# Four seams of a language-model tower: a maximum over partitions on TensorE, and a new order of work at three other stage boundaries

**Profiler page.** One profiled execution on the slowest core, in us unless ns is written; L12 is line 12 of the kernel. 1 busy time (PEld: TensorE's weight loads), 2 busy tenths in 40 slices (PEclk: granted clock), 3 DMA queues, 4 the chain that ended last, 5 costly groups with the idle time before them and its releaser, 6 DMA issues.

```text
span 1414.5 us, 25745 instructions
## 1 busy us (share of the span) xinstructions
PE 1358.1 (96%) x8508; PEld 1236.8 (87%) x8509; DVE 1069.7 (76%) x2023; ACT 737.4 (52%) x1395; POOL 471.2 (33%) x436
## 2 busy tenths in 40 slices
PE   4899999999999999999999799999999999999996
PEld 4799999999999899999888687888888889999996
DVE  3678877887987888888688795778746368787785
ACT  2466556656765765674533384767743233333332
POOL 5623322332242252235248502343404502222222
PEclk9999999999999999999999899999999999999998
DMA  7412321321321322211023332000062587788874
GB/s 202 163 48 72 110 81 48 121 93 46 121 93 46 121 69 70 99 40 53 16 88 131 132 97 79 30 22 30 7 287 103 187 286 244 251 257 254 248 242 101
DMA packets 46982, 169.26 MB, mean 120 GB/s; under 512 B 7088, under 2 KB 27184, under 8 KB 38352
## 3 DMA queue, kind: packets, MB, share of 16 engines
q1 hardware_dynamic: 30624, 117.27, 22.8%
q0 software_dynamic: 16304, 51.28, 12.9%
HBM read 118.96 MB, written 41.17 MB: 113 GB/s over the span
## 4 chain that ended last, share of the span: by engine, by line
PE 89%; DVE 5%; ACT 3%; issue 1%; DMA 1%; POOL 1%; POOLq 0%; DVEq 0%; ACTq 0%
PE bank L753 25%; PE bank L754 24%; PE bank L755 24%; PE bank L934 4%; PE bank L899 2%; PE bank L1054 2%; PE bank L747 1%; PE bank L740 1%; PE bank L905 1%; PE bank L925 1%; ACT hTr L1155 1%; ACT hTh L1158 1%; DVE hTl L1541 1%; PE bank L706 1%; PE bank L1073 1%
## 5 line engine op out<-in xcount | busy, mean ns | idle before, releaser
L1541 DVE TENSOR_TENSOR hTl<-hTr,hTh 128x512 fp32r<-128x512 f32 x192 | 200.6, 1068 | 65.3 <-ACT hTh L1158 65.2
L753 PE MATMUL bank<-w2h,hTh 128*128 128x256 f32 x768 | 222.6, 290 | 6.6 <-DVE w2l L1541 6.0
L548 POOL TENSOR_TENSOR ares<-an,rows_mem 128x1024 f32<-128x1024 f32 x24 | 85.1, 3546 | 400.7 <-DVE an L1509 400.6
L754 PE MATMUL bank<-w2l,hTh 128*128 128x256 f32 x768 | 218.4, 284 | 0.0
L755 PE MATMUL bank<-w2h,hTl 128*128 128x256 f32 x768 | 218.4, 284 | 0.0
L1155 ACT ACTIVATE hTr<-bank,colv 128x512 f32<-128x512 f32 x192 | 131.8, 686 | 124.0 <-PE bank L755 121.8
L753 PEld LDWEIGHTS bank<-w2h,hTh 128*128 128x128 f32 x768 | 148.3, 193 | 7.1 <-DVE w2l L1541 6.2
L753 PE MATMUL bank<-aTh,w1h 128*128 128x512 f32 x384 | 150.1, 391 | 1.0 <-DVE aTl L1541 1.0
L754 PE MATMUL bank<-aTl,w1h 128*128 128x512 f32 x384 | 149.7, 390 | 0.0
L755 PE MATMUL bank<-aTh,w1l 128*128 128x512 f32 x384 | 149.6, 390 | 0.0
L754 PEld LDWEIGHTS bank<-w2l,hTh 128*128 128x128 f32 x768 | 148.5, 193 | 0.1
(11 more groups left out here) (283 smaller groups left out, 3702.0 us busy)
## 6 DMA issues: line engine op xcount, KB each, us to landing
lo<-wg_lo SPq DMA_DIRECT2D x38, 1408.0 KB, 5.7
px<-in_wgu POOLq DMA_DIRECT2D x22, 448.0 KB, 4.8
wg_hi<-ph POOLq DMA_DIRECT2D x22, 448.0 KB, 2.8
wg_lo<-pl POOLq DMA_DIRECT2D x22, 448.0 KB, 4.2
wgh<-wg_hi SPq DMA_DIRECT2D x7, 1408.0 KB, 14.4
w1r<-in_w1T SPq DMA_DIRECT2D x6, 1024.0 KB, 5.0
w2r<-in_w2T SPq DMA_DIRECT2D x6, 1024.0 KB, 4.9
slots_x<-zero POOLq DMA_DIRECT2D x40, 130.0 KB, 4.9
```

Source lines behind the costliest of these rows:

```text
L548: pool.tensor_tensor(ares[b][:], an[b][:], ln1row[:, 0, ds(l * D, D)].unsqueeze(1).to_broadcast([P, GT, D]), ALU.mult)\
L753: pe.matmul(dst, wh, xh, start=first, stop=False, skip_group_check=shared)
L754: pe.matmul(dst, wh, xl, start=False, stop=False, skip_group_check=shared)
L1541: dve.tensor_tensor(part, whole, high_part, ALU.subtract).then_inc(ok, 1)
```

**Starting point.**

| | before |
|---|---|
| median of 3 runs | 1416.31 us (1415.75 to 1417.15) |
| profiled execution, its own time | 1416.26 us |
| its span | 1414.5 us |
| granted TensorE clock, mean | 0.985 |
| TensorE busy | 1358.1 us, 96% |
| VectorE busy | 1069.7 us, 76% |
| ScalarE busy | 737.4 us, 52% |
| GpSimd busy | 471.2 us, 33% |
| chain that ended last, by engine | PE 89%, DVE 5%, ACT 3%, issue 1%, DMA 1%, POOL 1% |
| largest lines of the chain | L753 25%, L754 24%, L755 24% (the three products of a split product) |

**Reference program.**

```python
def softmax_kernel(data, P, is_query):
    dd = einsum('bhnd,md->bhnm', dn * data, P)
    diag = (sum(data * data, -1) * 0.5 * dn * dn)[..., None]
    mx = max(dd, axis=-1) if is_query else max(dd)      # keys: one maximum over everything
    return ratio * (exp(dd - diag - mx) + EPS)

def attention(x):                                       # x = layernorm(h), 2048 x 256
    q, k, v = x @ Wq, x @ Wk, x @ Wv                    # 16 heads of 64
    qp, kp = softmax_kernel(q, P, True), softmax_kernel(k, P, False)
    D_inv = 1 / einsum('bhnm,bhm->bhn', qp, kp.sum(-2))
    ctx = einsum('bhnm,bhne->bhme', kp, v)
    return einsum('bhme,bhnm,bhn->bhne', ctx, qp, D_inv) @ Wo + bo

def mixture(x):                                         # x = layernorm(h)
    out = expert(x, sg, su, sd)                         # silu(x @ g.T) * (x @ u.T) @ d.T
    scores, idx = top_k(softmax(x @ wr.T + rb), 2)
    w = scores / scores.sum(-1), spread over 7 experts
    return out + sum(w[:, e] * expert(x, rg[e], ru[e], rd[e]) for e in range(7))

h = tower(ids)
h = h + attention(layernorm(h))
h = h + mixture(layernorm(h))
```

**Modification.**

- Keys: GpSimd's reduction of `mx1` over partitions is dropped. TensorE turns the column into a row, VectorE takes its maximum, a product with a row of ones spreads it over the partitions, VectorE negates it; the sum of squares of the last key half now comes behind this.
- End of the tower: the normalisation of group 1 comes ahead of the low parts of the turned tokens, and its square root before the fourth copy of feature weights.
- End of the queries: the products of the last attended half come ahead of the logits; the eight logits calls stand together, with one transposition between them; the exponential of the router comes before the first shared silu; the routing steps on VectorE move ahead by about one shared product.
- First routed tiles: `lo[0]` is now the buffer over `hres` and `lo[1]` the one over the shared weights; the first low load is issued before the last shared gate is done, and the first down weights are split behind the first products.

```diff
--- before.py
+++ after.py
...
 AX = mybir.AxisListType
-RMAX = bass.bass_isa.ReduceOp.max
 ds = bass.ds
...
         lo0, wdh1 = beneath(("lo0", [P, GW]), ("wdh1", [P, FIC, D]))
-        lo = [lo0, lo1]
+        lo = [lo1, lo0]
         wshh = sb("wshh", [P, EW], F32R)
...
             sp.wait_ge(slots_ok, 1)
+            sp.wait_ge(init_in, 16 * (NG - 1))
+            low_load(0, 0)
             sp.wait_ge(sgu_done, FIC * NG)
-            low_load(0, 0)
             sp.dma_start(wdn[:, LATE[1]:LATE[2]], d["wdn"][:, LATE[1]:LATE[2]]).then_inc(wdn_in, 16)
-            sp.wait_ge(init_in, 16 * (NG - 1))
             low_load(1, 1)
...
-            pool.wait_ge(mx_step, 2)
-            pool.partition_all_reduce(mxa[:], mx1[:], P, RMAX).then_inc(mxa_ok, 1)
             pool.wait_ge(ctx_done, 3)
...
+            def maximum_over_partitions():
+
+                pe.wait_ge(mx_step, 2)
+                pe.wait_ge(sq_ok, 2 * NT + 1)
+                pe.wait_ge(kset, 3)
+                pe.transpose(bank[0][0:1, 0:P], mx1[:], ident[:]).then_inc(mxa_ok, 1)
+                pe.wait_ge(mx_step, 3)
+                pe.matmul(bank[0][:, P:P + 1], onesk[0:1, :], mxa[0:1, :], start=True, stop=True).then_inc(mxa_ok, 1)
+
+            maximum_over_partitions()
             pe.wait_ge(ta2_evac, 2 * NG)
...
             last = NT // 2 - 1
+            pe.wait_ge(qsq_ok, 2 * NT + 1)
+            turn_r(0)
             attended(last, 1)
             pe.wait_ge(qe_ok, 2 * NT - 1)
-            for p in (0, 1):
-                turn_r(p)
+            turn_r(1)
             turn_features(last, 2)
...
             turn_features(last, 3)
-            for p in (4, 5, 6):
+            for p in (4, 5):
                 turn_r(p)
+            attended(last, 3)
+            turn_r(6)
             pe.wait_ge(h2_ok, NT + 1)
...
                 logits(p)
-            attended(last, 3)
-            for p in (4, 5, 6):
+            turn_r(7)
+            for p in (4, 5, 6, 7):
                 logits(p)
...
             shared_gate(0)
-            turn_r(7)
             shared_gate(1)
-            pe.wait_ge(aw_in, 80)
-            logits(7)
             for n in range(2, FIC * NG):
                 shared_gate(n)
-                if n == 6:
+                if n == 5:
                     pe.wait_ge(io_ok, 4)
...
                 if last and u == 3:
-                    for i in range(4):
+                    for i in range(3):
                         features_weights(i)
+                    root_group(1)
+                    features_weights(3)
                     normed_turned(0)
                     normed_turned(1)
-                    root_group(1)
                 if last and u == 2:
...
-            act.wait_ge(mx_step, 3)
+            act.wait_ge(mx_step, 4)
             for t in range(NT):
...
             q_turned(last, 1)
+            tokens_turned(0)
             q_exp(last, 3)
-            tokens_turned(0)
             tokens_turned(1)
...
             q_turned(last, 3)
+            tokens_turned(4)
+            tokens_turned(5)
             x_high(0)
-            for p in (4, 5, 6):
-                tokens_turned(p)
+            tokens_turned(6)
...
             pair_root(last + 1)
+            act.activation(lnsd[:, 2:3], eps4[:, 0:1], ACT.Exp)
             x_high(1)
+            tokens_turned(7)
+            act.wait_ge(rt_step, 3)
+            act.activation(pr[:], pr[:], ACT.Exp).then_inc(pe_exp, 1)
             shared_silu(0)
-            tokens_turned(7)
             shared_silu(1)
             shared_high(0)
-            act.wait_ge(rt_step, 3)
-            act.activation(pr[:], pr[:], ACT.Exp).then_inc(pe_exp, 1)
             for n in range(2, FIC * NG):
...
             group_stats(1)
+            group_apply(1)
             low_normed(0)
+            low(wp_evac, 4, wpk, wpkh[:], wpkl[:], wpkl_ok)
             low_normed(1)
-            low(wp_evac, 4, wpk, wpkh[:], wpkl[:], wpkl_ok)
-            group_apply(1)
...
             dve.tensor_reduce(mx1[:], mxk[:], AX.X, ALU.max).then_inc(mx_step, 1)
+            dve.wait_ge(mxa_ok, 1)
+            dve.tensor_reduce(mxa[0:1, :], bank[0][0:1, 0:P], AX.X, ALU.max).then_inc(mx_step, 1)
+            dve.wait_ge(mxa_ok, 2)
+            dve.tensor_scalar(nmx[:], bank[0][:, P:P + 1], -1.0, None, ALU.mult).then_inc(mx_step, 1)
             key_squares_sum(7, 3)
-            dve.wait_ge(mxa_ok, 1)
-            dve.tensor_scalar(nmx[:], mxa[:], -1.0, None, ALU.mult).then_inc(mx_step, 1)
             key_difference(7, 3)
...
             features(last, 3)
-            x_low(0)
             residual(last, 1)
...
             pair_aggr(last + 1)
+            x_low(0)
             pair_apply(last + 1)
...
-            shared_product(0)
             x_low(1)
-            shared_product(1)
-            shared_low(0)
             dve.wait_ge(aw_in, 80)
...
             step(dve.tensor_tensor(pr[:], lg[:], over_experts(rsm[:, 0, :]), ALU.subtract))
-            shared_product(2)
-            shared_low(1)
+            shared_product(0)
             dve.wait_ge(pe_exp, 1)
...
             step(dve.tensor_tensor(pr[:], pr[:], over_experts(rsm[:, 2, :]), ALU.mult))
+            shared_product(1)
+            shared_low(0)
             for t in range(NT):
...
             step(ins)
-            shared_product(3)
-            shared_low(2)
+            shared_product(2)
+            shared_low(1)
             for t in range(NT):
...
                 step(dve.tensor_copy(idxf[:, k, :], idx[:, :, k]))
-            shared_product(4)
-            shared_low(3)
+            shared_product(3)
+            shared_low(2)
             dve.wait_ge(io_ok, 6)
...
             dve.tensor_tensor(hots[:], hot[0][:], hot[1][:], ALU.add).then_inc(hots_ok, 1)
-            shared_product(5)
-            shared_low(4)
+            shared_product(4)
+            shared_low(3)
             step(dve.tensor_tensor(rsm[:, 0, :], top[:, :, 0], top[:, :, 1], ALU.add))
...
             step(dve.memset(offr[:, 0:4], 0.0))
-            shared_product(6)
-            shared_low(5)
+            shared_product(5)
+            shared_low(4)
             dve.wait_ge(cnt_done, 1)
...
             step(dve.tensor_tensor(pos[:], pos[:], offs[:, 0:8].unsqueeze(1).to_broadcast([P, NT, 8]), ALU.add))
-            shared_product(7)
-            shared_low(6)
-            shared_output(0)
+            shared_product(6)
+            shared_low(5)
             for k in range(2):
...
             dve.tensor_copy(sloti[:], slotf[:].rearrange("p k t -> p (k t)")).then_inc(hx_ok, 1)
-            for n in (8, 9, 10):
+            for n in (7, 8, 9, 10):
                 shared_product(n)
                 shared_low(n - 1)
+                if n == 7:
+                    shared_output(0)
             ne1 = NE - 1
...
             shared_output(NG - 1)
+            products(0, 0)
+            slots_low(0, 2)
             dve.wait_ge(wdn_in, 64)
...
             down_low(0, 0)
-            products(0, 0)
-            slots_low(0, 2)
             hidden_low(0, 0)
...
```

**Outcome.** Change in run time: -0.54%.

| | before | after |
|---|---|---|
| median (5 runs each, same session) | 1415.75 us (1415.41 to 1417.15) | 1408.86 us (1406.84 to 1410.88) |
| ratio to before, 95% interval | | 0.9946 (0.9932 to 0.9961) |
| profiled execution, its span | 1414.5 us | 1407.1 us |
| granted TensorE clock, mean | 0.985 | 0.982 |

The kernel is faster by about 7 us, and 9.9 us were forecast; 1408.86 us lies inside the range of 1402.8 to 1410.5 us.

A forecast was written before the change was run, and what follows sets the result against it. TensorE, busy 96% of the span, was taken to bound the kernel, gains coming only from holes between stages. The terms 5.0 + 1.2 + 1.0 + 1.8 + 0.9 = 9.9 us gave 1406.4 us; forecast 1406.5 us, range 1402.8 to 1410.5 us.

The forecast's parts named there:

- The maximum: Ahead of the token sums: steps of about 1.1 us replace the 5.62 us wait and 0.39 us reduction, 5.0 us less.
- The clock behind the maximum: First eight products behind the hole, 3.75 us against 1.83 us later: full clock would give 1.6 us, counted as 1.2 us.
- The tower seam: Normalising group 1 earlier removes its transposes' 3.4 us wait, but key projections then wait for token loads: 1.0 us gained.
- The end of the queries: Attended products ahead of the logits win 1.7 us, the 1.3 us token wait shrinks, low clock costs some: net 1.8 us.
- some 1.0 us: Shared gate behind the logits, which now stand in one run: it may stay longer at low clock, a loss of this size.
- The first routed tile: First routed tile waited 1.0 us for its low weights; loading them earlier takes 0.9 us away.
- The strongest way to end slower: Moved loads on busy DMA engines leave each of 38 routed tiles 0.4 us short of weights: 1421.6 us.

**Why the prediction was right, and where its sum was not.**

The main cause of the measured 6.9 us (1415.75 to 1408.86 us, ratio 0.9946) is the key maximum over partitions by TensorE. With this part alone the kernel took 1410.64 us against 1417.03 us, a ratio of 0.9953 (0.9936 to 0.9971). In the traces it brought the first key exponential forward by 4.93 us in the changed kernel, and by 4.93 us again when it stood alone. What the other three parts add together lies within the noise of the kernel times (0.9946 against 0.9953, intervals overlapping). In the trace of the changed kernel they are small gains and a loss where a gain was forecast.

The forecast was 9.9 us. The two profiled executions differ by 6.0 us, not counting 1.5 us by which the changed kernel led before its first changed instruction, and 3.8 of the 3.9 us that are missing lie at the end of the queries. The kernel times came 3.0 us short of the sum, and the time lies inside the range because that reached 4.0 us above the forecast.

**The maximum: forecast 5.0 us, 4.93 us in the trace.** Right in mechanism and size. A transposition, a row maximum, a one-column product and a negation took about 1.3 us from the per-partition maximum to the first exponential, where the wait for GpSimd, its reduction and the negation took 6.2 us. The forecast's own figures, 5.62 and 0.39 us less 1.1 us, give 4.9 us. The lead was still there at the end of the kernel with this part alone: 6.2 us, of which 1.7 us were there before the changed instructions.

**The clock behind the maximum: forecast 1.2 us, 0.5 us in the trace.** The stretch at half clock (1.2 instead of 2.4 GHz) fell from 10.2 us, of which TensorE idled through the first 4.5, to 3.4 us. TensorE's weight loads then waited 0.6 us for the high part of the first tile's second half and 0.7 us for its low part, so the clock was not all that held it. The 0.5 us are no clear gain of the change: with the maximum alone this passage lost 0.1 us, and with the end of the queries alone, where nothing was changed here and the stretch lasted 10.2 us, it won 0.6 us.

**The tower seam: forecast 1.0 us, 1.15 us in the trace.** The 3.4 us wait for the normalised second group went, and a 2.1 us wait for token loads came in its place, as the prediction had it.

**The end of the queries: forecast a net gain of 1.8 us, in the trace a loss of 2.0 us.** This is the step that failed, and in it the term of "some 1.0 us" for the low clock. The prediction charged the shared gate behind the logits, not the logits. Its gains came: the attended products took 1.81 us instead of 3.49 us, and the 1.3 us wait for turned tokens went. But the changed kernel ran at half clock for 13.65 us without a break, from 1023 to 1037 us; the 64 narrow products (8 columns each) took 4.08 and 6.63 us and the first gate began at half clock. The kernel before had two stretches of 3.4 us with full clock between, and its 64 products took 6.9 us. With the transpositions and the gate the low clock so cost some 5 us more than before, by the rows, where 1.0 us was put. With wide products put between the narrow ones the clock stayed full throughout in the one execution that was profiled, which speaks for the narrow products as what lets it fall. The new order is not what makes the stretch long: with the old order put back into the changed kernel the half clock lasted 13.65 us too, and the passage lost 3.4 us. Like for like, then, the new order is about 1.5 us better, near to the forecast 1.8 us. What the forecast lacked is that the length of the low stretch differs between executions of much the same passage: in seven profiled executions without added products it was broken in two, both of the old order, and unbroken in five, two of the old order and three of the new. In the two broken ones the clock fell 3.5 us after the start of the first logits product, in the five unbroken ones 2.5 to 3.0 us after it. What decides that stays open. The end of the queries alone, on the kernel before, gave 1417.29 us against 1417.91 us, a ratio of 0.9997 (0.9988 to 1.0007), which leaves room for 1.5 us, but not for 1.8 us.

**The first routed tile: forecast 0.9 us, 1.4 us in the trace, but by other terms.** The 1.0 us wait for low weights went. TensorE ran these first tiles at full clock, where before it had run 3.4 us of them at half clock, some 1.7 us. Against that, the down split behind the first products made the first down projection wait 0.7 us and cost 1.0 us of lead. With that split put back ahead the trace lost only 0.4 us there; the kernel took 1407.64 us, a ratio of 0.9927 (0.9909 to 0.9946) to before, which the kernel times don't tell from the 0.9946 (0.9932 to 0.9961) of the change.

**What the prediction did not see: the parts lean on each other.** It priced each seam by itself. With the end of the queries put back as it was and the rest left changed, the kernel took 1415.67 us (ratio 0.9992), though the new end of the queries alone on the kernel before gains nothing that can be measured. The first low load now goes to a buffer that lies over the residual, so it waits for the store of the third group, and that store is issued behind the slot loads. With late routing steps the load went out at 1133.82 us and TensorE stood still for 3.9 us; with the old buffer and wait for that load the wait was 1.1 us and the kernel took 1412.95 us (ratio 0.9965). The earlier routing steps repair what the moved load would break.

**The strongest way to end slower, routed tiles short of weights, did not come.** From the third tile to the last the lead went from 7.62 to 7.45 us.

A clock of two levels that follows TensorE's activity is also what the Trainium skill tells, in "TensorE: Matmul & The Clock Gate", Part 1. The trace agrees on the two levels, 0.50 and 1.00 granted. The trace of the changed kernel also shows that a TensorE counted as busy for a whole stretch can lose its clock: it was busy for all of 1020 to 1035 us, and the clock fell at 1023 us, while it ran products of 8 columns.

**What to carry to other kernels.**

A reduction over partitions of one number each, on the path between two stages, is better made by TensorE and VectorE when both are idle there anyhow: 1.3 us took the place of 6.2 us. A buffer chosen because it comes free early is only as early as the last thing that frees it; follow that chain back through the queue that issues it before counting the gain, and undo the parts of a joint change one at a time. Price a run of products with few columns at half clock, and the start of what follows it as well, and look at more than one execution before you compare two orders of such a passage: its time varied by some 3 us between executions with the same order here.

**What the runs showed of the hardware.**

- 32 logits products of 8 columns took 3.49 us at full clock, 0.11 us each, and 6.63 us at half clock, 0.21 us each, with TensorE busy all the while. The clock fell about 3 us into the run, in the old order at 1031.5 us after a start at 1028.0 us, in the new at 1023.2 us after 1020.3 us.
- GpSimd's reduction of one number per partition is a record of 0.38 us, but it began 5.62 us after its input was ready, on an engine that had been idle for 7.3 us. What passes in that time the trace doesn't show.
- In the changed kernel with the old end of the queries, a store of 512 KB issued at 1118.91 us behind two loads of down weights (2176 and 1536 KB) landed only about 14 us later, by the wait that it ended; a load of 1408 KB took 5.6 us in the median.
- Four normalising instructions of VectorE took 3.48 us beside a GpSimd operation, against 1.38 us in the kernel before, where GpSimd was done by then. Three of the four took their usual 0.4 us; the second took 2.5 us and ended at 696.56 us, just after GpSimd's operation at 696.41 us. The rows of the kernel after:

```profile
693.73 3.48 DVE L1644 TENSOR_SCALAR hn<-hres,lnm,lnrs 128x256 f32<-128x256 f32 x4
...
693.98 2.43 POOL L595 TENSOR_TENSOR hres<-hres,rowv 128x1024 f32<-128x1024 f32 x1
```

The Trainium skill tells in "SBUF — State Buffer", section "SBUF: two separate sides", that VectorE and GpSimd share one pair of ports, and that a VectorE instruction in a mode with two ports, or with two inputs in SBUF beside a GpSimd instruction that reads SBUF, and the instruction of GpSimd shut each other out for their whole length. The 2.1 us that were added here fit the 2.43 us of GpSimd's operation; whether these VectorE instructions ran in such a mode the trace doesn't show, and no run took GpSimd's operation away.
